# A third matmul buffer, one block's sums moved to SBUF, and two convolutions made neighbours

**Profile.** How to read it: one execution, slowest core, us unless ns; L and a number is a source line. 1 busy time by engine, 2 the same in 40 slices (tenths; PEclk the granted TensorE clock), 3 DMA queues, 4 the chain that set the end, 5 groups by cost and what they waited for, 6 DMA issues and landing times.

```text
span 1770.4 us, 33482 instructions
## 1 busy us (share of the span) xinstructions
PE 1716.8 (97%) x11684; PEld 781.5 (44%) x11684; DVE 1570.5 (89%) x1460; ACT 1568.1 (89%) x1890; POOL 1309.7 (74%) x1028
## 2 busy tenths in 40 slices
PE   3799999999999999999999999999999999999997
PEld 1344444444444444444444444444444444444443
DVE  1799989999999999999989899999989989899995
ACT  4999999989999999989999999999999999888972
POOL 1878777777777778777777777778777787777772
PEclk9999999999999999999999999999999999999999
DMA  6756867767676776867667676776767668666552
GB/s 212 237 202 205 251 222 232 228 224 233 222 240 222 238 226 213 252 216 243 221 220 242 219 241 217 243 223 218 243 221 241 221 216 245 199 222 203 186 179 107
DMA packets 207672, 391.47 MB, mean 221 GB/s; under 512 B 23056, under 2 KB 154128, under 8 KB 199312
## 3 DMA queue, kind: packets, MB, share of 16 engines
q1 hardware_dynamic: 207504, 389.32, 68.6%
HBM read 185.80 MB, written 67.11 MB: 143 GB/s over the span
## 4 chain that ended last, share of the span: by engine, by line
PE 93%; DVE 2%; ACT 2%; issue 1%; DMA 1%; POOL 0%; SPq 0%; DVEq 0%; ACTq 0%; POOLq 0%
PE mm L915 25%; PE mm L903 25%; PE mm L837 24%; PE mm L851 13%; PE mm L875 6%; DVE acc L765 2%; DMA x_sum<-x 1%; ACT prod L630 1%; ACT h L603 0%; DMA sel<-experts 0%; PE mm L933 0%; PE mm L924 0%; ACT h L653 0%; DVE x_d L791 0%; ACT x_sum L572 0%
## 5 line engine op out<-in xcount | busy, mean ns | idle before, releaser
L446 POOL TENSOR_TENSOR part_sum<-part_sum,prod 128x1008 f32<-128x1008 f32 (+3 forms) x512 | 1191.0, 2326 | 384.9 <-ACT prod L630 359.4
L765 DVE SCALAR_TENSOR_TENSOR acc<-h,sel,acc 128x1008 f32<-128x1008 f32 (+3 forms) x1024 | 1248.4, 1259 | 17.0 <-ACT h L603 7.0
L630 ACT ACTIVATE prod<-h,sel 128x1008 f32<-128x1008 f32 (+3 forms) x512 | 569.2, 1126 | 0.0
L837 PE MATMUL mm<-x_d,sel 128*128 128x512 f32 x1024 | 485.4, 598 | 21.0 <-DMA sel<-experts 11.8
L903 PE MATMUL mm<-h,proj_w 128*128 128x512 f32 x1024 | 458.2, 600 | 4.1 <-ACT h L653 3.0
L837 PEld LDWEIGHTS mm<-x_d,sel 128*128 128x128 f32 x1024 | 195.7, 192 | 268.4 <-issue 211.9
L603 ACT ACTIVATE h<-mm,sel 128x1024 f32<-128x1024 f32 x192 | 231.0, 1203 | 84.0 <-PE mm L837 83.9
L903 PEld LDWEIGHTS mm<-h,proj_w 128*128 128x128 f32 x1024 | 189.8, 190 | 235.4 <-issue 232.8
L915 PE MATMUL mm<-out_s,pw_s 128*128 128x512 f32 x512 | 248.2, 607 | 6.6 <-ACT out_s L679 4.2
L915 PE MATMUL mm<-out_d,pw_s 128*128 128x512 f32 x512 | 241.4, 594 | 0.0
L653 ACT ACTIVATE h<-acc,sel 128x1024 f32<-128x1024 f32 x128 | 153.9, 1202 | 13.9 <-DVE acc L765 13.9
(11 more groups left out here) (65 smaller groups left out, 867.0 us busy)
## 6 DMA issues: line engine op xcount, KB each, us to landing
x_slot<-xs SPq DMA_DIRECT2D x64, 1056.0 KB, 5.6
h_slot<-h_rows SPq DMA_DIRECT2D x512, 132.0 KB, 2.6
x_sum<-x SPq DMA_DIRECT2D x64, 512.0 KB, 6.8
x_d<-x SPq DMA_DIRECT2D x64, 512.0 KB, 4.3
h<-conv_out SPq DMA_DIRECT2D x256, 128.0 KB, 2.5
h2s<-sconv_out SPq DMA_DIRECT2D x256, 128.0 KB, 2.0
x_res<-x SPq DMA_DIRECT2D x64, 512.0 KB, 3.8
out<-x_res SPq DMA_DIRECT2D x64, 512.0 KB, 3.0
```

Of the source, the lines that this page charges most:

```text
L446: nc.gpsimd.tensor_tensor(total, total, prod[:, (n - 1) % PRODS, rows, x0:x1], ALU.add).then_inc(pool_add, 1)
L630: nc.scalar.activation(dst[:, r0 - ROWS * c:r1 - ROWS * c, x0:x1], h[:, POOL_BLOCK, r0 + dy:r1 + dy, x0 + dx:x1 + dx], ACT.Copy, scale=wei ...
L765: nc.vector.scalar_tensor_tensor(dst, src, w, dst, ALU.mult, ALU.add).then_inc(dve_tap[b], 1)
L837: mmul = nc.tensor.matmul(ps[:, HALF * n:HALF * (n + 1)], weights(par, b // 2, X_EXP + P * (b % 2), P), x_d[:, par, ROWS * c + ROWS // 2 * ...
```

**Old kernel.**

| | before |
|---|---|
| median of 3 runs | 1772.0 us (1770.83 to 1772.24) |
| the profiled execution's own time | 1772.22 us |
| its span | 1770.4 us |
| TensorE matmul busy | 1716.8 us (97%) |
| VectorE busy | 1570.5 us (89%) |
| ScalarE busy | 1568.1 us (89%) |
| GpSimd busy | 1309.7 us (74%) |
| mean granted clock of TensorE | 0.995 |
| idle of GpSimd just before its adds | 384.9 us, of it 359.4 for ScalarE's products |

**Task.**

```python
h = silu(dwconv3(x_s, sw_dw) * sbn1_s + sbn1_b)
out_s = silu(conv1x1(h, sw_pw) * sbn2_s + sbn2_b)
g = silu(mean(x_d) @ rw1.T + rb1)                     # router, per image
gate = top 2 of softmax(g @ rw2.T + rb2)
def expert(we, s1, b1, wd, s2, b2, wp, s3, b3):       # 128 -> 256 -> 128 channels
    h = silu(conv1x1(x_d, we) * s1 + b1)
    h = silu(dwconv3(h, wd) * s2 + b2)
    return conv1x1(h, wp) * s3 + b3 + x_d
out_d = sum over experts of gate * expert(x_d)
out = conv1x1(concat([out_s, out_d]), pw) * bn_s + bn_b + x
```

**Patch.**

`mm` gets a third buffer. PSUM has no room for it beside two `acc` tiles, so `acc1`, the sums of block 1, becomes an SBUF tile, and `acc0` stays in PSUM. In TensorE's list "sconv" moves behind "final" 1 and "expand" 2, so that the two convolutions stand next to each other ahead of the projection. The lists of the other engines are laid out anew for it. VectorE's arithmetic is unchanged; its taps of block 1 now read `h` and `acc1` in SBUF and write `acc1` in SBUF.

```diff
+BUFFERS = 3
...
-PE_ORDER = (("expand", 0, 2), ("final", 0, -1), ("expand", 3, 3), ("sconv", 1), ("final", 1, -1), ("expand", 2, 3),
+PE_ORDER = (("expand", 0, 2), ("final", 0, -1), ("expand", 3, 3), ("final", 1, -1), ("expand", 2, 3), ("sconv", 1),
             ("conv", 1), ("router", 9), ("logit", 8), ("proj", 0), ("expand", 1, 3), ("spw", 0))
...
-DVE_ORDER = (("tap", 0, 5, 0), ("tap", 1, 0, 1), ("tap", 0, 6, 0), ("final", 0, -1), ("invert", 1, 6),
-             ("tap", 1, 1, 1), ("tap", 0, 7, 0), ("tap", 1, 2, 1), ("tap", 0, 8, 0), ("final", 1, -1),
-             ("tap", 1, 3, 1), ("tap", 1, 4, 1), ("compare", 8), ("tap", 1, 5, 1), ("invert", 0, 7),
-             ("tap", 1, 6, 1), ("tap", 0, 1, 1), ("tap", 1, 7, 1), ("proj", 1, 0), ("tap", 0, 2, 1),
-             ("proj", 0, 0), ("tap", 0, 3, 1), ("tap", 1, 8, 1), ("tap", 0, 4, 1))
+DVE_ORDER = (("tap", 1, 3, 3), ("invert", 1, 7), ("final", 0, 1), ("tap", 1, 4, 3), ("final", 1, 1),
+             ("tap", 1, 5, 3), ("tap", 0, 1, 3), ("compare", 10), ("tap", 1, 6, 3), ("tap", 0, 2, 3),
+             ("tap", 1, 7, 3), ("tap", 0, 3, 3), ("invert", 0, 9), ("tap", 1, 8, 3), ("proj", 1, 2),
+             ("tap", 0, 4, 3), ("proj", 0, 2), ("tap", 0, 5, 3), ("tap", 1, 0, 4), ("tap", 0, 6, 3),
+             ("tap", 1, 1, 4), ("tap", 0, 7, 3), ("tap", 1, 2, 4), ("tap", 0, 8, 3))
...
-    return {g: (n % 2, order[n - 2] if n >= 2 else None) for n, g in enumerate(order)}
+    return {g: (n % BUFFERS, order[n - BUFFERS] if n >= BUFFERS else None) for n, g in enumerate(order)}
...
-        acc = [ctx.enter_context(nc.psum_tensor(f"acc{s}", [P, ROWS, W], F32)) for s in range(2)]
-        mm = [ctx.enter_context(nc.psum_tensor(f"mm{s}", [P, PX], F32)) for s in range(2)]
+        acc = [ctx.enter_context(nc.psum_tensor("acc0", [P, ROWS, W], F32)), sb("acc1", [ROWS, W])]
+        mm = [ctx.enter_context(nc.psum_tensor(f"mm{s}", [P, PX], F32)) for s in range(BUFFERS)]
```

More of the change, by code:

```diff
@@ L109 @@
-SP_ORDER = (("unshuffle_conv", 1), ("unshuffle_sconv", 1), ("load_res", 1), ("store", 0, 0), ("load_slots", 3),
-            ("fetch", 8), ("load_sum", 11), ("store", 1, -2), ("fill_slots", 3), ("load_xd", 6))
+ACT_ORDER = (("shared_hidden", 2, 3), ("conv", 1, 3), ("shared_hidden", 3, 3), ("prod", 6, 3), ("conv", 2, 3),
+             ("conv", 3, 3), ("expert", 1, 3), ("expand", 1, 5), ("shared_out", 2), ("prod", 7, 3), ("prod", 8, 3),
+             ("prod", 0, 4), ("expand", 0, 5), ("prod", 1, 4), ("sum", 12), ("expert", 0, 3), ("expand", 3, 6),
+             ("prod", 2, 4), ("expert", 2, 3), ("center", 0, 4), ("expand", 2, 6), ("prod", 3, 4),
+             ("shared_hidden", 0, 4), ("prod", 4, 4), ("shared_hidden", 1, 4), ("silu", 11), ("hidden", 12),
+             ("prod", 5, 4), ("conv", 0, 4))
@@ new lines @@
+DVE_ORDER = (("tap", 1, 3, 3), ("invert", 1, 7), ("final", 0, 1), ("tap", 1, 4, 3), ("final", 1, 1),
[3 more added lines that the diff above has]
+             ("tap", 1, 1, 4), ("tap", 0, 7, 3), ("tap", 1, 2, 4), ("tap", 0, 8, 3))
+POOL_ORDER = (("route", 26, 7), ("route", 14, 9), ("route", 19, 8), ("add", 4, 3), ("route", 27, 7),
+              ("route", 3, 10), ("add", 5, 3), ("route", 20, 8), ("route", 28, 7), ("add", 6, 3), ("add", 7, 3),
+              ("route", 15, 9), ("route", 29, 7), ("route", 4, 10), ("route", 5, 10), ("route", 6, 10),
+              ("route", 7, 10), ("route", 8, 10), ("route", 9, 10), ("route", 10, 10), ("add", 8, 3),
+              ("route", 16, 9), ("route", 21, 8), ("route", 30, 7), ("route", 17, 9), ("add", 1, 4),
+              ("route", 18, 9), ("route", 22, 8), ("route", 31, 7), ("route", 23, 8), ("add", 2, 4),
+              ("route", 11, 10), ("route", 12, 10), ("route", 13, 10), ("route", 0, 11), ("route", 24, 8),
+              ("route", 1, 11), ("add", 3, 4), ("route", 2, 11), ("route", 25, 8))
@@ L113 @@
+SP_ORDER = (("store", 1, -1), ("unshuffle_conv", 2), ("unshuffle_sconv", 2), ("fetch", 9), ("load_slots", 4),
+            ("store", 0, 1), ("load_res", 2), ("load_xd", 7), ("load_sum", 12), ("fill_slots", 4))
 AHEAD = {"router": 9, "logit": 8}
```

**Predicted.** TensorE bounds the kernel before at 26.49 us per step; afterwards contention between VectorE and GpSimd makes it 28 to 30: 1772 + 64 x (28 to 30 - 26.5) = 1870 to 2000 us. Predicted 1930 us, range 1757 to 2010.

**Effect.** Slower: a run takes 17.5% more time than it did.

The kernel after takes 2081.68 us (median of 4 runs, 2081.12 to 2082.53) against 1772.12 us before (1770.83 to 1772.67 in 4 runs): ratio 1.1749, 95% interval 1.1732 to 1.1767. That is 310 us, or 17.5%, slower. It was forecast slower, but the time lies above the stated range.

What follows compares the result with a forecast made beforehand.

Steps and rivals of the forecast that it cites:

- TensorE is the bound before, by 2 us per step: Kernel before: TensorE, 97% busy, sets the 26.49 us step; VectorE and ScalarE stand only 2 us per step behind.
- The taps of block 1 would exclude GpSimd's adds: VectorE's eight accumulating taps and GpSimd's eight adds per step, both reading SBUF, cannot overlap and queue for one resource.
- The contention was to make a step 28 to 30 us long, 1930 us in all: Queued taps and adds take 28.7 us per step, exceeding 26.49; VectorE waits, ScalarE and TensorE wait for it: likeliest 1930 us.
- A tap without a PSUM operand would shorten to 1.16 us: VectorE's block 1 taps: an estimated 1.16 us instead of 1.26, making the contending work nearer 27.9 us per step.
- The adjacent convolutions would save 0.19 us per step, 12 us: On TensorE, one entry and one exit stage around the convolutions go: 12 us in all, giving 1760 us without contention.
- The third buffer would be worth next to nothing: The third `mm` buffer relaxes waits, but TensorE waits almost nowhere, so it gains next to nothing.
- The other side: VectorE's taps and GpSimd's adds overlap, or only GpSimd, with 7.9 us slack per step, slows: 1760 us; chance of faster 0.28.

**Why the prediction was right in direction and too small.**

**TensorE is the bound before, by 2 us per step.** Right: TensorE was 97% busy, VectorE and ScalarE 89%.

**The taps of block 1 would exclude GpSimd's adds.** Right, and it is the main cause of the 310 us lost. Moving block 1's sums to SBUF gave half of VectorE's taps two SBUF inputs, and these can't run while one of GpSimd's operations does, which read and write SBUF (whether its reads or its writes are what counts was not separated). Three measurements show it. With the sums in SBUF and nothing else changed the kernel took 2376.3 us. With one of the two inputs of these taps moved back to PSUM, the sums still written to SBUF, it took 1774.6 us. And in the kernel after, with GpSimd's adds cut to one row and VectorE's work untouched, the 2081.7 us fell to 1739.9, while the mean tap fell from 1721 to 1262 ns. The Trainium skill ("SBUF — State Buffer", section "Who interferes with whom") says that of two such instructions the one that comes second blocks until the first has finished; the trace agrees, since a tap issued during an add of 2.36 us took 2.59 us and ended 1.07 us after the add did, and an 8-element operation of GpSimd took 1.17 us behind a tap. Of the 512 taps with two SBUF inputs, 431 were issued during a GpSimd operation, and all of them ended 1.00 to 1.24 us behind it.

**The contention was to make a step 28 to 30 us long, 1930 us in all.** This step failed; the mechanism was right and its price too small. A step took 31.4 us, by VectorE's 2011.0 us of busy time over 64 steps. The prediction had added up the two engines' contending instructions, eight adds of 2.33 us and eight taps of 1.26 (28.7 us, or 27.9), and taken that sum, with a little on top, for the step. But VectorE has other work in a step, and it loses the waits on top of all its work. With the adds cut to one row it is busy 1515.4 us, 23.7 per step; with the whole adds 2011.0, 31.4. The difference of 495.6 us is time held up: (1708.2 - 1238.6) us on the taps, 0.92 us for each of the 512 with two SBUF inputs, and 33 us on the 64 first products of block 1, 0.75 us long when free (neighbouring instructions overlap a little, so the parts come to 7 us more than the whole). VectorE's idle time took up 151 us of it (1735.2 - 1515.4 = 219.8 us idle with the short adds, 2079.6 - 2011.0 = 68.6 with the whole ones). The rest, 344 us, is the difference of the two profiled spans, as busy and idle time add up to the span. The sum that was wanted is the work of the engine that is held up, plus its number of contending instructions times the wait for each.

Another repair of the old sum gives nearly the same figure and is not the reason: with GpSimd's other operations ((1309.7 - 1191.0) / 64 = 1.9 us per step) and block 1's first product (0.75 us) it comes to 31.3 us. If that sum were the limit, one of the two contending kinds would be running all the time. From 500 to 1500 us of the kernel after, one of them was running or held up for 909 us only, while VectorE was busy for 996.

**A tap without a PSUM operand would shorten to 1.16 us.** Wrong: with GpSimd's adds cut to one row these taps took 1266 ns on average, against 1259 before. Only the first product of the block, SBUF to SBUF with one input, became shorter: 0.75 us for 1024 elements instead of 1.29. The Trainium skill ("VectorE: DVE Perf Modes", section "Mode 2×_2P — use both read ports for one tensor") describes a faster mode for operations with one input, which reads one SBUF tensor through both read ports; the shorter product agrees. It too can be held up: its greatest duration in the kernel after was 2768 ns, where GpSimd's adds were long, and 752 ns where they were cut to one row.

**The adjacent convolutions would save 0.19 us per step, 12 us.** Right in kind, too small. With GpSimd's adds cut to one row in both kernels, which takes nearly all the contention away, the change was worth 32.3 us (1772.2 to 1739.9). The entry and exit were priced correctly (0.19 us), but each convolution also held TensorE 1.89 us from start to start and the first of the adjacent pair only 1.76, the second 1.86: 0.16 us more per step. The 0.36 us make 23 us in 64 steps. The rest is mostly at the ends, in the profiled executions of these two: the first projection starts 3.4 us earlier (at 76.19 us instead of 79.56), and from the start of the last but one projection to the end it takes 39.2 us instead of 46.6. The Trainium skill ("TensorEngine Tiling (Array Packing)", section "Key Properties") says that a change of tiling mode drains TensorE; the shorter stages between equal tilings agree where TensorE runs without waits. In the kernel after, where it waits for VectorE, the first convolution of the pair took 1.88 or 1.89 us in 14 steps and 1.75 in 10; why is open.

**The third buffer would be worth next to nothing.** Not settled: it was never run without the new lists. For the kernel with contention, the new lists and the third buffer together brought 2376.3 us down to 2081.7. The interleaving that the change brings puts a tap of block 0, which an add does not disturb, between most taps of block 1, which may be how the lists help; no run shows it.

**The other side: the two kinds overlap, or only GpSimd is slowed, and the time is 1760 us.** It did not come: the two kinds don't overlap, and it is not only GpSimd that is slowed. GpSimd's adds grew by 7%, its few-element operations from 0.2 to some 1.1 us in many places, and the taps by 37%.

**What to carry to other kernels.**

Before a tile moves from PSUM to SBUF, count which VectorE instructions get two SBUF inputs by it, and what GpSimd does at that time; eight such reads per step cost 602 us here with the old lists (2376.3 against 1774.6), and all that the change brought without the contention, the adjacent convolutions included, was worth 32. Price contention on the engine that is held up and has little slack: all its work, plus for each contending instruction a good part of what the other engine's instruction lasts (0.92 us against adds of 2.33 here, with half the taps free of it between). When TensorE's stages change tiling, put those of equal tiling side by side, and price a transition by start-to-start times of the stage before, the stage itself and the stage behind.

**What was not expected of the hardware.**

- A few-element operation of GpSimd that normally lasts 0.2 us took 1.1 to 1.2 us when a tap of VectorE with two SBUF inputs was running. One such operation, least/median/greatest ns, before and after:

```profile
L458 POOL TENSOR_TENSOR norm<-prob x16: 194/194/195, 22.3 to 1582.0; 128x1 f32<-128x1 f32 x16
L459 POOL TENSOR_TENSOR norm<-prob x16: 193/1173/1183, 21.6 to 1874.1; 128x1 f32<-128x1 f32 x16
```

- GpSimd's busy time rose by 364 us (1309.7 to 1673.8), of which only 87 were the adds. So a busy share can rise without any more work.
- Where GpSimd's adds are short, a tap with both tensors in SBUF is about as long as one with the sums in PSUM: 1262 against 1259 ns, means over all 1024 taps of either kernel, half of them with both tensors in SBUF in the first.
- A stage of 64 small tiled matmuls held TensorE 1.89 us when full-size matmuls stand on both sides and 1.76 us when a stage of the same tiling follows, as long as TensorE runs without waits; behind a wait 1.88 us was seen for the latter too.
